# Counting used one-hot blocks by threes and handing PSUM banks over as two, two and one

### Which function is being tuned?

```python
def _egnn_conv(x, src, dst, edge_attr, W_msg, W_edge, W_root, b):
    msg = x[src] @ W_msg + edge_attr @ W_edge
    agg = jax.ops.segment_max(msg, dst, num_segments=x.shape[0])
    agg = jnp.where(jnp.isneginf(agg), 0.0, agg)
    return agg + x @ W_root + b
...
c1 = jax.nn.leaky_relu(_egnn_conv(X, src, dst, edge_attr, W1_msg, W1_edge, W1_root, b1))
c2 = jax.nn.leaky_relu(_egnn_conv(c1, src, dst, edge_attr, W2_msg, W2_edge, W2_root, b2))
```

### What does the change do?

Two counters change their step. TensorE now raises the counter of used one-hot blocks once after every third block, by three, and once at the end of a turn by what is left (four), where it raised it by one after every block; the waits on it are as before. And the five banks of picked rows are handed over in groups of two, two and one: TensorE reports a bank closed only at a group's end, ScalarE copies a group in one instruction, VectorE adds a group's pairs in one instruction, and TensorE waits once per group before it writes to the banks again.

```diff
--- before.py
+++ after.py
@@ -62,6 +62,10 @@
 PICKS = 10
 PBANKS = PICKS // 2
 EBANKS = 8 - PBANKS
+PGROUPS = [(a, min(2, PBANKS - a)) for a in range(0, PBANKS, 2)]
+NPG = len(PGROUPS)
+PSTART = {a: g for g, (a, n) in enumerate(PGROUPS)}
+PEND = {a + n - 1 for a, n in PGROUPS}
 PK = PICKS * P
 EGROUPS = [(a, min(5, TURN - a)) for a in range(PICKS, TURN, 5)]
 NEG = len(EGROUPS)
@@ -79,6 +83,7 @@
 DVE_FIRST = tuple(b for b in range(NB) if b not in ACT_FIRST)
 SPLIT_B = 13
 BANKED = 3
+SHARE = 3
 STRIP = MB * P
 STRIPS_IN, SPLITS = 4, 3
 BY_POOL, AHEAD = 6, 3
@@ -1660,12 +1665,12 @@
 
             def take_rows(k):
 
-                for i in range(PBANKS):
-                    a_.wait_ge(closed, PBANKS * k + i + 1)
+                for g, (a, n) in enumerate(PGROUPS):
+                    a_.wait_ge(closed, NPG * k + g + 1)
                     if k >= 1:
-                        a_.wait_ge(paired, PBANKS * (k - 1) + i + 1)
-                    nc.scalar.activation(pairs[:, 2 * i:2 * i + 2, :, :].rearrange("p i a f -> p (i a f)"),
-                                         m.ps[:, i, 0:4 * D], ACT.Copy).then_inc(picked, 1)
+                        a_.wait_ge(paired, NPG * (k - 1) + g + 1)
+                    nc.scalar.activation(pairs[:, 2 * a:2 * (a + n), :, :].rearrange("p (b i) a f -> p b (i a f)", i=2),
+                                         m.ps[:, a:a + n, 0:4 * D], ACT.Copy).then_inc(picked, 1)
 
             low = [b for b in BY_ACT if b < SPLIT_B]
             high = [b for b in BY_ACT if b >= SPLIT_B]
@@ -1724,11 +1729,12 @@
             onehots(1, low)
             v.wait_ge(seeded, 1)
 
-            def add_pairs(k, i):
-
-                v.wait_ge(picked, PBANKS * k + i + 1)
-                nc.vector.tensor_tensor(msg[:, k % 2, 2 * i:2 * i + 2, :], pairs[:, 2 * i:2 * i + 2, 0, :],
-                                        pairs[:, 2 * i:2 * i + 2, 1, :], ALU.add).then_inc(paired, 1)
+            def add_pairs(k, g):
+
+                a, n = PGROUPS[g]
+                v.wait_ge(picked, NPG * k + g + 1)
+                nc.vector.tensor_tensor(msg[:, k % 2, 2 * a:2 * (a + n), :], pairs[:, 2 * a:2 * (a + n), 0, :],
+                                        pairs[:, 2 * a:2 * (a + n), 1, :], ALU.add).then_inc(paired, 1)
 
             def add_terms(k, e):
 
@@ -1746,9 +1752,9 @@
                     v.wait_ge(rst[k % 2][0], 16 * (k // 2))
                 for j in range(TURN):
                     if j < PICKS:
-                        if j % 2 == 0:
-                            add_pairs(k, j // 2)
-                            v.wait_ge(paired, PBANKS * k + j // 2 + 1)
+                        if j % 2 == 0 and j // 2 in PSTART:
+                            add_pairs(k, PSTART[j // 2])
+                            v.wait_ge(paired, NPG * k + PSTART[j // 2] + 1)
                     elif j in ESTART:
                         add_terms(k, ESTART[j])
                         v.wait_ge(added, NEG * k + ESTART[j] + 1)
@@ -1839,10 +1845,11 @@
 
                 onehot_made(k, first, b)
                 for i in range(PICKS):
-                    if b == 0 and not first and i % 2 == 0:
-                        pe.wait_ge(picked, PBANKS * k + (i // 2 + 1 - PBANKS))
+                    if b == 0 and not first and i % 2 == 0 and i // 2 in PSTART:
+                        pe.wait_ge(picked, NPG * k + (PSTART[i // 2] + 1 - NPG))
                     mm = pick_tile(b, i)
-                mm.then_inc(used, 1)
+                if b % SHARE == SHARE - 1:
+                    mm.then_inc(used, SHARE)
 
             def pick_by_bank(k, odd, half, first):
 
@@ -1855,13 +1862,14 @@
                     for b in range(NB - BANKED, NB):
                         for i in (2 * bank, 2 * bank + 1):
                             mm = pick_tile(b, i)
-                        if bank == PBANKS - 1:
-                            mm.then_inc(used, 1)
+                        if bank == PBANKS - 1 and b == NB - 1:
+                            mm.then_inc(used, BANKED + (NB - BANKED) % SHARE)
                     for i in (2 * bank, 2 * bank + 1):
                         at = 2 * D * (i % 2)
                         mm = nc.tensor.matmul(m.ps[:, bank, at:at + D], ea[:, odd, i, :], wl[:], start=False,
                                               stop=(i % 2 == 1), skip_group_check=True)
-                    mm.then_inc(closed, 1)
+                    if bank in PEND:
+                        mm.then_inc(closed, 1)
 
             def edge_terms(k, odd, half, first, e):
 
```

### What does the profiler show before the change?

The page is one execution under the profiler, slowest core; times in us unless marked ns, Lnnn a source line. Parts: engine busy times, 40 slices in busy tenths (PEclk is TensorE's granted clock), DMA queues, the critical chain, the costliest instruction groups (busy, mean ns, idle before and its releaser), DMA issues. The chain is left out here.

```text
span 2524.1 us, 59625 instructions
## 1 busy us (share of the span) xinstructions
PE 2057.6 (82%) x23672; PEld 1883.9 (75%) x23672; DVE 1708.9 (68%) x4701; ACT 914.6 (36%) x1320; POOL 1308.8 (52%) x1025
## 2 busy tenths in 40 slices
PE   4494569999999999997985897888887578888860
PEld 4232259999999999997975896777776567777760
DVE  8998985555555555557456995776775356777656
ACT  0394530000000000000235564776773166777620
POOL 0460047787777787770001443666665346666651
PEclk9995569999999999998987997999998589999975
DMA  3594003223232233221004872344333034434421
GB/s 132 152 385 180 1 14 30 22 21 31 21 31 21 26 26 30 22 21 23 2 1 159 299 298 71 116 137 134 118 115 117 17 86 139 126 116 135 127 76 27
DMA packets 150652, 227.45 MB, mean 90 GB/s; under 512 B 87633, under 2 KB 109809, under 8 KB 147090
## 3 DMA queue, kind: packets, MB, share of 16 engines
q1 hardware_dynamic: 68754, 186.03, 20.6%
q0 software_dynamic: 74688, 28.51, 11.8%
q10 hardware_dynamic: 6976, 9.75, 1.2%
HBM read 123.37 MB, written 100.84 MB: 89 GB/s over the span
## 5 line engine op out<-in xcount | busy, mean ns | idle before, releaser
L655 PE MATMUL ps<-parts,at 128*128 128x192 f16 x11250 | 944.6, 247 | 20.4 <-DVE parts L754 10.5
L655 PEld LDWEIGHTS ps<-parts,at 128*128 128x128 f16 x11250 | 936.0, 98 | 23.6 <-issue 19.3
L1835 PE MATMUL ps<-yparts,source_onehots_c 128*128 128x192 f16 x7000 | 675.8, 247 | 110.1 <-issue 88.7
L1835 PEld LDWEIGHTS ps<-yparts,source_onehots_c 128*128 128x128 f16 x7000 | 566.1, 98 | 189.9 <-issue 165.2
L697 POOL DMA_INDIRECT weight_matrix<-w,place x392 | 612.0, 1561 | 162.4 <-issue 95.6
L1627 POOL DMA_INDIRECT messages_c<-y_table,srci_sb x504 | 496.9, 986 | 373.6 <-PE ps L1835 160.6
L783 DVE SCALAR_TENSOR_TENSOR t<-ps,coef,g 128x96 f32<-128x96 f32 x400 | 127.1, 318 | 243.8 <-PE ps L655 209.0
L725 ACT ACTIVATE ea_limbs<-ea_in,ea_scale 128x392 f16<-128x392 f32 x32 | 19.9, 621 | 739.6 <-DMA ea_in<-in_eaT 731.5
L1710 DVE TENSOR_SCALAR source_onehots_c<-sources_spread,shift 128x1280 f16<-128x1280 f16 x512 | 281.0, 559 | 0.3
L1655 ACT ACTIVATE source_gaps_c<-sources_spread,unshift 128x1280 f16<-128x1280 f16 x188 | 256.4, 1364 | 23.5 <-issue 7.6
L1759 DVE SCALAR_TENSOR_TENSOR messages_c<-messages_c,brk 128x96 f32<-128x96 f32 x784 | 249.6, 318 | 17.3
(11 more groups left out here) (386 smaller groups left out, 1922.2 us busy)
## 6 DMA issues: line engine op xcount, KB each, us to landing
weight_matrix<-blank SPq DMA_DIRECT2D x27, 1600.0 KB, 19.7
weights<-weight_matrix SPq DMA_DIRECT2D x25, 1728.0 KB, 8.5
run_max<-messages_c SPq DMA_DIRECT2D x28, 960.0 KB
ea_c<-edge_limbs SPq DMA_DIRECT2D x28, 896.0 KB
edge_limbs<-ea_limbs SPq DMA_DIRECT2D x128, 98.0 KB
run_max<-messages_c SPq DMA_DIRECT2D x28, 384.0 KB
sources_spread<-sources_by_tile ACTq DMA_DIRECT2D x26, 320.0 KB
messages_c<-y_table,srci_sb POOLq DMA_INDIRECT x504
```

The costliest lines, as they stand in the source:

```text
L655: mm = nc.tensor.matmul(m.ps[:, bank, 0:2 * D], m.at[:, s, blk * P:(blk + 1) * P], parts[:, s, :], start=(s == 0), stop=(s == NB - 1))
L1835: return nc.tensor.matmul(m.ps[:, i // 2, at:at + 2 * D], hot[:, b, i * P:(i + 1) * P], parts[:, b, :], start=(b == 0 and i % 2 == 0), sto ...
```

### How fast was the old version?

| what | value |
|---|---|
| median of 3 runs | 2345.9 us (2341.87 to 2348.33) |
| span of the profiled execution | 2524.1 us |
| PE busy | 2057.6 us (82%) |
| DVE busy | 1708.9 us (68%) |
| ACT busy | 914.6 us (36%) |
| POOL busy | 1308.8 us (52%) |
| mean granted TensorE clock | 0.911 |
| picks, line 1835 | 7000 matmuls |

### Did it help?

Run time stayed within half a per cent, up by 0.35%.

The changed kernel takes 2355.0 us (median of 4 runs, 2351.5 to 2356.6), the kernel before 2345.6 us in the same comparison (4 runs, 2341.9 to 2348.3). The ratio is 1.0035, with a 95% interval of 1.0023 to 1.0047: 9.4 us more.

The account below looks back on a forecast made before the run. The prediction took TensorE to bound the edge convolutions. Fewer increments were to save 9 us and the grouped handoff to cost 5 us, net 4 us less: 2342 us, between 2316 and 2360 us.

Parts of the forecast that it names:

- TensorE sets the pace of the turns, and GpSimd and ScalarE, which wait for it, don't count: Edge convolutions, 28 turns of 28 to 29 us: TensorE sets pace; ScalarE idles 163.7 us, GpSimd 135.7 us.
- Seventeen increments fewer a turn give about 9 us: TensorE's picks: dropping 17 of 25 used-counter increments per turn saves at most 18 us in all; half taken, 9 us.
- The copy of two banks takes about 0.85 us and costs TensorE 0.2 us a turn: Handoff at a turn's end: two-bank copies start later, banks two and three return later; 0.2 us a turn, 5 us charged.
- VectorE's fewer and later pair sums are off the path: VectorE's pair sums of 0.35 us become fewer and start later, off the path; no cost charged.
- The last gathers, released together, cost nothing: A turn's last two gathers, both released at its end, are needed a turn's greater part later; no cost.
- a wait of TensorE for the second copy: Strongest opposing case: increments free, TensorE waits 0.6 us in each of 28 turns, 2362 us; chance of slower overall 0.26.

### Why the prediction missed: the convolutions are as long as GpSimd's gathers, and VectorE stretches those

**The main cause.** GpSimd gathers without a break in both kernels, so each convolution lasts as long as its 252 gathers. The grouped handoff makes a gather longer, 998 ns before and 1011 ns after, because VectorE's instructions fall on the gathers differently: its one-hot writes above all, and in part its pair sums, which the change made longer. With VectorE's one-hots left out from the second turn on, the kernel takes 2327.1 us with the handoff of before and 2328.0 us with the grouped one, gathers 958 ns in both: the 9.4 us are gone.

The next table is worked out from each profile: the stretch from the first gather's start to the last one's end, in both convolutions together, and the profiled span without it. The medians come from four comparisons, in which the kernel before took 2345.6, 2344.3, 2345.3 and 2347.1 us.

| kernel | median us | mean gather ns | both stretches us | rest of span us |
|---|---|---|---|---|
| before, profiled again | 2345.6 (in the first comparison) | 998 | 656.0 | 1690.9 |
| counter by threes alone | 2344.5 | 990 | 652.0 | 1686.9 |
| ScalarE in groups, VectorE singly | 2350.8 | 1005 | 659.7 | 1691.2 |
| grouped handoff alone | 2354.7 | 1013 | 663.5 | 1689.4 |
| after | 2355.0 | 1011 | 662.7 | 1689.1 |
| one-hots ahead of the maximum, handoff of before | 2344.5 | 992 | 652.8 | 1688.4 |
| short one-hots, handoff of before | 2329.3 | 963 | 638.3 | 1689.5 |
| short one-hots, grouped | 2333.9 | 971 | 642.3 | 1689.5 |
| no VectorE one-hots, handoff of before | 2327.1 | 958 | 635.7 | 1690.7 |
| no VectorE one-hots, grouped | 2328.0 | 958 | 635.7 | 1690.5 |

The rest of the span stays within 4.3 us while the stretches move by 28 us. The kernel before and the one with the counter by threes alone, which the measured times can't tell apart, have 656.0 and 652.0 us, the kernel after 662.7 us: 6.7 and 10.7 us more, on either side of the measured 9.4 us. Each is a single execution.

How a gather is stretched shows in the timeline. First the kernel before (its second profile), then the kernel after at about the same time, then the kernel after with a pair sum of two banks (start us, us, engine, line, operation, idle before):

```profile
1628.12 1.13 POOL L1627 DMA_INDIRECT messages_c<-y_table,srci_sb  x1 [0.31 <-issue]
1628.58 0.55 DVE L1710 TENSOR_SCALAR source_onehots_c<-sources_spread,shift 128x1280 f16<-128x1280 f16 x1
1629.04 0.35 DVE L1730 TENSOR_TENSOR messages_c<-picked_pairs_c 128x192 f32<-128x192 f32 x1
...
1629.55 1.01 POOL L1627 DMA_INDIRECT messages_c<-y_table,srci_sb  x1 [0.30 <-PE ps L1835]
1629.66 0.55 DVE L1710 TENSOR_SCALAR source_onehots_c<-sources_spread,shift 128x1280 f16<-128x1280 f16 x1
```

```profile
1626.96 0.55 DVE L1715 TENSOR_SCALAR source_onehots_c<-sources_spread,shift 128x1280 f16<-128x1280 f16 x1
1627.12 1.21 POOL L1632 DMA_INDIRECT messages_c<-y_table,srci_sb  x1 [0.30 <-issue]
...
1627.65 0.55 DVE L1715 TENSOR_SCALAR source_onehots_c<-sources_spread,shift 128x1280 f16<-128x1280 f16 x1
...
1628.63 0.97 POOL L1632 DMA_INDIRECT messages_c<-y_table,srci_sb  x1 [0.30 <-PE ps L1841]
```

```profile
1584.58 0.54 DVE L1736 TENSOR_TENSOR messages_c<-picked_pairs_c 128x384 f32<-128x384 f32 x1
1584.65 1.41 POOL L1632 DMA_INDIRECT messages_c<-y_table,srci_sb  x1 [0.30 <-issue]
```

A gather that begins 0.16 us into a one-hot write takes 1.21 us; one that meets a write in its middle takes 1.13 us, and one that meets it within 0.11 us of its start 0.97 to 1.01 us. One that begins 0.07 us into a pair sum of two banks takes 1.41 us. Of the twelve longest gathers of the kernel after, eleven begin under such a sum (1.40 to 1.41 us); the other (1.55 us) stands at the first convolution's start. Counted over all 504 gathers, those with no VectorE instruction beside them average 0.95 us before and 0.94 us after, those beside a one-hot 1.01 and 1.03 us, and 93 gathers exceed 1.05 us before and 141 after. The next table sorts them, from the same two profiles, by what VectorE is doing as the gather begins (of two instructions under way, the later one). It adds up what they take over 0.944 us each; a one-hot that comes later in a gather counts in whatever row the gather stands.

| VectorE as the gather begins | before: gathers, mean us, over 0.944 us in all | after |
|---|---|---|
| nothing | 77, 0.946, 0.2 us | 86, 0.943, 0 us |
| sum of edge terms | 87, 0.950, 0.5 us | 74, 0.972, 2.1 us |
| running maximum | 169, 0.985, 6.9 us | 180, 0.970, 4.6 us |
| pair sum | 37, 1.110, 6.2 us | 35, 1.204, 9.1 us |
| one-hot write | 134, 1.044, 13.4 us | 129, 1.085, 18.2 us |

Most of the rise is in the one-hots' row, and 2.9 us of it in that of the pair sums, which last 0.35 us for one bank and 0.55 us for two. With the one-hots left out, the pair sums' row still rises, from 1.4 to 3.0 us, and that of the running maximum falls by about as much, from 5.7 to 3.9 us: that both kernels end at 958 ns is in part a balance, and no proof that the one-hots alone make the difference.

The Trainium skill's page "SBUF — State Buffer", section "Who interferes with whom", says that VectorE in a two-port performance mode, if it issues first, holds a pair of ports that it shares with GpSimd for the whole instruction, and that a DMA issued by GpSimd then looks stalled. The runs agree with the direction: without the one-hot writes 958 ns, with them 990 to 1013. No row tells the mode, and the loss is less than one 0.55 us instruction in all but one gather of each kernel: the others take up to 1.36 us before and 1.41 us after against 0.94 us alone. In the kernel before, the 21 gathers whose only one-hot write began 0.6 us or more after them stay at 0.95 us.

**The steps of the prediction, one by one.**

- *TensorE sets the pace of the turns, and GpSimd and ScalarE, which wait for it, don't count.* This step failed, and the rest hung on it. It was read from an execution of 2524.1 us, 178 us over the measured time, in which TensorE stalled. In a profile of 2346.8 us the same kernel shows TensorE turns of 21.8 us without a gap, and 18 gathers that need 23.4 us; GpSimd, put down as waiting for used blocks, never stood longer than its fixed 0.3 us between two gathers of a convolution.
- *Seventeen increments fewer a turn give about 9 us.* They give nothing: the counter by threes alone took 2344.5 us against 2344.3 us. The 85 ns against 82 ns a pick that the estimate came from weren't the increment's price: without stalls 60 picks take 4.95 us, 82.5 ns each, with an increment after every tenth as after every thirtieth, and a turn of TensorE lasts 21.8 us with either counter. The Trainium skill's "TensorE: Matmul & The Clock Gate", section "The cost: per-tile semaphore tail", adds about 26 ns for each increment to the tail of a group of packed tiles that each raise one; no run here shows it in the pace.
- *The copy of two banks takes about 0.85 us and costs TensorE 0.2 us a turn.* The copy's size was right, 0.81 us, but TensorE waited for no copy, and its pace isn't the limit over many turns. With VectorE's one-hots out of the way the grouped handoff cost 0.9 us in all, within the measurement.
- *VectorE's fewer and later pair sums are off the path.* This step failed too. TensorE waited for none of them, and yet they act on the time: a sum of two banks lasts 0.55 us instead of 0.35, and the gathers that begin under one average 1.20 us instead of 1.11; the sums also move VectorE's other instructions against the gathers. With the copies in groups and the sums bank by bank the kernel took 2350.8 us against 2345.3 us for the kernel before, somewhat over half the loss; with the sums in groups as well it took, in another comparison, 2354.7 against 2344.3 us, the whole.
- *The last gathers, released together, cost nothing.* That held, as GpSimd never stood for more than 0.3 us between two gathers.

The forecast was 2342 us where 2355.0 us were measured. The upper end of the range, 2360 us, was argued from a wait of TensorE for the second copy that never came. That 2355.0 us lies under it is luck; the loss has another cause.

**Open.** Why this grouping lets more gathers run long, and not fewer, was not derived, and no run separates what the longer pair sums cost by themselves from what they cost by moving the one-hots. Moving each one-hot ahead of its tile's running maximum gave 2344.5 us against 2347.1 us, too little to settle how much can be won by order alone.

### What carries over to other kernels?

Compare the profiled span with the measured time first: where they differ by several per cent, waits and gaps in that profile may belong to that execution alone, and the limiting engine may be another, as it was here. Then divide each engine's work per turn by its count, fixed gap included; an engine that never stands for longer than its own gap is the limit, even at 56% busy. Where that engine is GpSimd issuing gathers, as here, VectorE's work beside them can be part of their price, and a change that rearranges VectorE is to be judged by the mean gather too.

### What was not expected of the hardware?

- A gather's time on GpSimd is not fixed: 0.94 us alone, up to 1.36 us where it begins under one of VectorE's f16 one-hot writes in the kernel before (but for one of 1.54 us), and up to 1.41 us where it begins under an f32 pair sum of two banks in the kernel after. Taking 468 of those writes away (18 per turn in 26 turns) shortened the 504 gathers by 20 us in all, from 502.9 to 482.7 us.
- Cutting these writes to a tenth of their columns gave back most but not all of it: 963 ns with the handoff of before and 971 ns with the grouped one, against 958 ns without them.
- Raising a counter after every tenth matmul left a turn of TensorE at 21.8 us, the same as raising it after every thirtieth.
